# A state-space and mixture-of-experts block: up weights loaded behind the gate weights, all input statistics ahead of the recurrence, and every fourth product with C on GpSimd

**Trace summary.** The page is one execution under the profiler, slowest core; times in us unless marked ns, Lnnn a source line. Parts: engine busy times, 40 slices in busy tenths (PEclk is TensorE's granted clock), DMA queues, the critical chain, the costliest instruction groups (busy, mean ns, idle before and its releaser), DMA issues.

```text
span 410.7 us, 6893 instructions
## 1 busy us (share of the span) xinstructions
PE 337.8 (82%) x2244; PEld 292.7 (71%) x2244; DVE 334.3 (81%) x674; ACT 315.5 (77%) x591; POOL 288.1 (70%) x322
## 2 busy tenths in 40 slices
PE   6756832589998988976789999798899999999992
PEld 6655621459787867755668777587788887999992
DVE  4398823997999999999889999998889999994340
ACT  3796407786997995889679889997799879884853
POOL 4276942993778988679876965987647688738355
PEclk9997755686999999989989999999899999999998
DMA  7196890029540000098200009750000000000000
GB/s 203 51 290 221 271 343 12 0 67 347 203 195 15 3 0 2 9 346 360 113 0 15 1 6 283 308 242 2 2 0 2 1 3 0 27 1 2 27 2 26
DMA packets 16292, 41.07 MB, mean 100 GB/s; under 512 B 1632, under 2 KB 11040, under 8 KB 13568
## 3 DMA queue, kind: packets, MB, share of 16 engines
q1 hardware_dynamic: 16256, 40.63, 28.0%
HBM read 39.32 MB, written 1.31 MB: 99 GB/s over the span
## 4 chain that ended last, share of the span: by engine, by line
PE 23%; POOL 19%; DVE 17%; ACT 15%; issue 11%; DMA 7%; SPq 6%; POOLq 0%; DVEq 0%; ACTq 0%
PE shared L632 12%; DVE da L1028 10%; POOL dbx L1258 6%; PE shared L716 5%; SPq L544 5%; DMA ring<-up_t 3%; POOL dbx L1264 3%; ACT da L828 3%; ACT L828 3%; PE y_ps L624 2%; DMA bc_scratch<-dbl 2%; PE shared L754 2%; DVE ring L1062 2%; POOL ffn_sum L1275 2%; DVE hc L1049 2%
## 5 line engine op out<-in xcount | busy, mean ns | idle before, releaser
L1028 DVE TENSOR_TENSOR_SCAN da<-da,dbx 128x256 f32<-128x256 f32 (+1 forms) x128 | 118.9, 951 | 16.9 <-ACT da L828 16.3
L828 ACT ACTIVATE da<-dt,a_neg 128x256 f32<-128x256 f32 (+1 forms) x192 | 97.2, 541 | 18.6 <-DVE hc L1049 10.9
L624 PE MATMUL y_ps<-ident,hc 128*128 128x128 f32 x512 | 83.9, 296 | 32.9 <-DVE hc L1052 23.3
L624 PEld LDWEIGHTS y_ps<-ident,hc 128*128 128x128 f32 x512 | 64.1, 151 | 50.5 <-DVE hc L1052 27.3
L1264 POOL TENSOR_TENSOR dbx<-u,bc 128x1024 f32<-128x1024 f32 x31 | 73.3, 2368 | 22.2 <-DVE da L1028 12.5
L1258 POOL TENSOR_TENSOR dbx<-u,bc 128x1024 f32<-128x1024 f32 x32 | 76.1, 2379 | 17.7 <-DVE da L1028 17.4
L632 PE MATMUL shared<-x2t_hi,ffn_hi 128*128 128x256 f32 (+1 forms) x216 | 78.2, 362 | 8.9 <-ACT ring L842 4.3
L716 PE MATMUL shared<-down_sb,ring 128*128 128x128 f32 x576 | 72.6, 276 | 3.7 <-DVE ring L1062 2.1
L716 PEld LDWEIGHTS shared<-down_sb,ring 128*128 128x128 f32 x576 | 68.3, 192 | 6.7 <-issue 3.2
L632 PE MATMUL shared<-x2t_hi,ffn_lo 128*128 128x256 f32 (+1 forms) x216 | 71.1, 329 | 0.0
L632 PE MATMUL shared<-x2t_lo,ffn_hi 128*128 128x256 f32 (+1 forms) x216 | 70.9, 328 | 0.0
(11 more groups left out here) (144 smaller groups left out, 488.5 us busy)
## 6 DMA issues: line engine op xcount, KB each, us to landing
bc<-bc_scratch SPq DMA_DIRECT2D x18, 1024.0 KB, 7.7
bc<-bc_scratch SPq DMA_DIRECT2D x24, 512.0 KB, 9.1
bc<-bc_scratch SPq DMA_DIRECT2D x8, 256.0 KB, 4.9
ring<-gate_t SPq DMA_DIRECT2D x1, 1152.0 KB, 10.5
down_sb<-down_t SPq DMA_DIRECT2D x1, 1152.0 KB, 12.4
ring<-up_t SPq DMA_DIRECT2D x1, 1152.0 KB, 13.0
x<-x_in SPq DMA_DIRECT2D x3, 256.0 KB, 4.3
ring<-conv_t SPq DMA_DIRECT2D x1, 512.0 KB, 4.5
```

Source lines behind the costliest of these rows:

```text
L624: final = nc.tensor.matmul(y_ps[:, i * P:(i + 1) * P], hc[:, m % 2, i * P:(i + 1) * P], ident[:], is_transpose=True, start=False, stop=(n ...
L828: final = nc.scalar.activation(da[m % DA_RING][:, i * size:(i + 1) * size], dt[:, rot(s, c), pass_tokens(p)], ACT.Exp, scale=a_neg[:, c, n ...
L1028: final = nc.vector.tensor_tensor_scan(da[m % DA_RING][:, cols_i], da[m % DA_RING][:, cols_i], dbx[:, m // 2 % 2, m % 2, cols_i], carry[:, ...
```

**Old kernel.**

| what | us |
|---|---|
| median of three runs (lowest to highest) | 415.57 (412.07 to 419.53) |
| the profiled execution, its time | 412.51 |
| span of its profile | 410.7 |
| busy: TensorE (PE) | 337.8 (82%) |
| busy: VectorE (DVE) | 334.3 (81%) |
| busy: ScalarE (ACT) | 315.5 (77%) |
| busy: GpSimd (POOL) | 288.1 (70%) |
| mean granted clock of TensorE | 0.925 of full |

**Reference program.**

```python
def attn(x):                       # on layernorm(x)
    xs, z = split(x @ W_in)
    xc = silu(causal_conv(xs, conv_w) + conv_b)         # 4 taps
    dbl = xc @ W_x
    dt = softplus(dbl[..., :64] @ W_dt + b_dt)
    Bm, Cm = dbl[..., 64:80], dbl[..., 80:96]
    dA = exp(dt[..., None] * -exp(A_log))
    dBx = (dt * xc)[..., None] * Bm[:, :, None, :]
    def step(h, inp):              # over tokens
        dA_t, dBx_t, C_t = inp
        h = dA_t * h + dBx_t
        return h, einsum('bdn,bn->bd', h, C_t)
    y = scan(step) + xc * D_param
    return (y * silu(z)) @ W_out

def ffn(x):                        # on layernorm(x)
    comb = softmax(top2(x @ router_w.T + expert_bias))  # placed by expert
    expert_out = (silu(x @ ew_gate.T) * (x @ ew_up.T)) @ ew_down.T   # 8 experts
    return shared_expert(x) + sum(comb * expert_out)

x = x + layernorm(attn(layernorm(x)))
out = x + layernorm(ffn(layernorm(x)))
```

**Modification.** The raw up weights get a place of their own: three quarters behind the gate weights, one quarter in `ffn_one`. Their loads are issued directly behind the gate weights' load, and no longer wait for the gate weights' split. The statistics of all input chunks, and their reciprocal deviations, are made before the step loop. In 30 of the 128 steps (7, 11, ... 123) the scan writes to `states` in SBUF and GpSimd, not VectorE, multiplies by C; the waits on `hc` are counted on two semaphores. All tables of ticks and the order of the PSUM banks are rewritten to fit; of these only a few lines are shown.

```diff
+UP_PART = (SPLITS // 2 - 1) * SPLIT_COLS
...
+ON_POOL = (7, 11, 15, 19, 23, 27, 31, 35, 39, 43, 47, 51, 55, 59, 63, 67, 71, 75, 79, 83, 87, 91, 95, 99,
+           103, 107, 111, 115, 119, 123)
...
-    "split": (193, 257, 258, 289, 385, 450, 545, 674),
+    "split": (257, 289, 291, 292, 321, 449, 450, 545),
-    "stats_a": (-210, -190, -1, 257, 1042),
+    "stats_a": (-210, -190, -1000, -1000, -1000),
+    "weigh": (259, 386, 513, 643, 770, 897, 1026, 1157, 1283, 1412, 1537, 1666, 1793, 1922, 2050, 2179, 2305, 2433,
+              2561, 2689, 2817, 3009, 3073, 3202, 3330, 3457, 3588, 3715, 3841, 3970),
...
-    "up_w": (2,),
...
+def weighed_by_pool(m):
+    return sum(k <= m for k in ON_POOL)
 def tiles_of(b):
...
         hc = sb("hc", [P, 2, TOKENS])
+        states = sb("states", [P, TOKENS])
         yd = sb("yd", [P, HALVES, TOKENS])
...
-        ffn_raw = flat_work[:, 0:FFNS * D_FF]
-
-        bn = {k: sb(f"bn_{k}", [P, TILES, 6]) for k in "abcf"}
-        mv = {k: sb(f"mv_{k}", [P, TILES, 2]) for k in "abcf"}
-        ve = {k: sb(f"ve_{k}", [P, TILES]) for k in "abcf"}
-        rs = {k: sb(f"rs_{k}", [P, TILES]) for k in "abcf"}
-        minus_mean = {k: sb(f"minus_mean_{k}", [P, TILES]) for k in "abcf"}
+        gate_raw = flat_work[:, 0:FFNS * D_FF]
+        up_raw = flat_work[:, FFNS * D_FF:FFNS * D_FF + UP_PART]
...
             cols_i = slice(at, at + SPLIT_COLS)
-            return ffn_hi[:, w, cols_i], ffn_lo[:, w, cols_i], ffn_raw[:, cols_i]
+            raw = (gate_raw[:, cols_i] if w == 0 else up_raw[:, cols_i] if at < UP_PART else up_rest)
+            return ffn_hi[:, w, cols_i], ffn_lo[:, w, cols_i], raw
...
         block = ctx.enter_context(nc.Block())
+        def wait_weighed(eng, m):
+            if weighed_by_pool(m) < m + 1:
+                eng.wait_ge(hc_ready, m + 1 - weighed_by_pool(m))
+            if weighed_by_pool(m):
+                eng.wait_ge(hc_pool, weighed_by_pool(m))
         @block.sync
         def _(sp):
...
-                    sp.wait_ge(hc_ready, D_STATE * (first_pass(s) - 1) + r1)
+                    wait_weighed(sp, D_STATE * (first_pass(s) - 1) + r1 - 1)
                 for i in range(2):
                     sp.dma_start(bc[:, i, r0:r1, cols_k],
                                  bc_scratch[s, i, r0:r1, cols_k].rearrange("(a n) t -> a n t", a=1)
                                  .to_broadcast([P, r1 - r0, cols_k.stop - cols_k.start])).then_inc(bc_loaded[i][j], 16)
-            def load_ffn(i):
-                sp.dma_start(ffn_raw, (gate_t, up_t)[i].rearrange("d e f -> d (e f)")).then_inc(ld_ffn[i], 16)
+            def load_ffn():
+                up = up_t.rearrange("d e f -> d (e f)")
+                sp.dma_start(gate_raw, gate_t.rearrange("d e f -> d (e f)")).then_inc(ld_ffn[0], 16)
+                sp.dma_start(up_raw, up[:, 0:UP_PART]).then_inc(ld_ffn[1], 16)
+                sp.dma_start(up_rest, up[:, UP_PART:]).then_inc(ld_ffn[1], 16)
             sp.dma_start(x[:, 0, 0:2], x_in[0][:, 0:2]).then_inc(ld_first_x, 16)
             sp.dma_start(conv_raw, conv_t.rearrange("(a k) c -> a k c", a=1)
...
                 for j in range(len(PIECES)):
                     if (k := SP_TICKS.at(f"bc{j}", g)) is not None:
                         load_bc(k, j)
-                if SP_TICKS.at("up_w", g) is not None:
-                    sp.wait_ge(ffn_w_ready, SPLITS // 2)
-                    load_ffn(1)
                 if (b := SP_TICKS.at("out", g)) is not None:
                     sp.wait_ge(out_ready, b + 1)
                     sp.dma_start(out[BLOCKS[b][0]][:, tile_slice(b)],
...
                                          start=(i == 0), stop=False, skip_group_check=True)
-                pe.wait_ge(hc_ready, m + 1)
+                if m in ON_POOL:
+                    pe.wait_ge(hc_pool, weighed_by_pool(m))
+                else:
+                    pe.wait_ge(hc_ready, m + 1 - weighed_by_pool(m))
...
                 if m >= DA_RING:
-                    act.wait_ge(hc_ready, m - DA_RING + 1)
+                    k = m - DA_RING
+                    if k in ON_POOL:
+                        act.wait_ge(scanned, k + 1)
+                    else:
+                        act.wait_ge(hc_ready, k + 1 - weighed_by_pool(k))
...
                     hi, lo, raw = split_piece(i)
-                    act.wait_ge(ld_ffn[2 * i // SPLITS], 16)
+                    act.wait_ge(ld_ffn[2 * i // SPLITS], 32 if 2 * i >= SPLITS else 16)
...
                 taken_up = p >= 1 and carries(p - 1)
                 if taken_up:
                     dve.wait_ge(carried, carried_before(m - D_STATE) + 1)
+                if m in ON_POOL and weighed_by_pool(m - 1):
+                    dve.wait_ge(hc_pool, weighed_by_pool(m - 1))
                 size = (t1 - t0) * P
                 for i, c in enumerate(halves):
                     cols_i = slice(i * size, (i + 1) * size)
-                    final = nc.vector.tensor_tensor_scan(da[m % DA_RING][:, cols_i], da[m % DA_RING][:, cols_i],
+                    to = states if m in ON_POOL else da[m % DA_RING]
+                    final = nc.vector.tensor_tensor_scan(to[:, cols_i], da[m % DA_RING][:, cols_i],
                                                          dbx[:, m // 2 % 2, m % 2, cols_i],
                                                          carry[:, n, c:c + 1] if taken_up else 0.0,
                                                          ALU.mult, ALU.add)
                 final.then_inc(scanned, 1)
+                if m in ON_POOL and carries(p):
+                    dve.wait_ge(scanned, m + 1)
+                    nc.vector.tensor_copy(carry[:, n, :], half_view(states[:, 0:2 * size])[:, :, size - 1]
+                                          ).then_inc(carried, 1)
             def weigh(m):
...
                 dve.wait_ge(a_exp_ready, 1)
                 nc.vector.tensor_scalar(a_neg[:].rearrange("p c n -> p (c n)"), a_exp[:], -1.0, None,
                                         ALU.mult).then_inc(a_ready, 1)
+                first_stats(2)
                 dve.wait_ge(folded, 1)
                 nc.vector.tensor_copy(w_fold, half_view(y_ps[:])).then_inc(fold_ready, 1)
+                first_stats(3)
+                first_stats(4)
             def first_steps():
...
             for g in DVE_TICKS.span:
                 if (m := step_at(g)) is not None:
                     scan(m)
-                if (m := step_at(g - STEP // 2)) is not None:
+                if (m := step_at(g - STEP // 2)) is not None and m not in ON_POOL:
                     weigh(m)
...
+            def weigh(m):
+                p, n = divmod(m, D_STATE)
+                s, halves, t0, t1 = PASSES[p]
+                pool.wait_ge(scanned, m + 1)
+                for j, (r0, r1) in enumerate(PIECES):
+                    if r0 <= n < r1:
+                        pool.wait_ge(bc_loaded[1][j], 16 * (chunk_of(p) + 1))
+                pool.wait_ge(summed, m - 1)
+                size = (t1 - t0) * P
+                if len(halves) == 1:
+                    nc.gpsimd.tensor_tensor(hc[:, m % 2, :], states[:], bc[:, 1, n, :], ALU.mult).then_inc(hc_pool, 1)
+                else:
+                    nc.gpsimd.tensor_tensor(half_view(hc[:, m % 2, 0:2 * size]), half_view(states[:, 0:2 * size]),
+                                            bc[:, 1, n:n + 1, pass_tokens(p)].to_broadcast([P, HALVES, size]),
+                                            ALU.mult).then_inc(hc_pool, 1)
             def add_ffn(b, e):
                 tl = tile_slice(b)
                 wait_free(pool, "down", b, e)
...
                 nc.gpsimd.tensor_scalar(d_diag[:, c, :], ident[:], d_par[:, c:c + 1], None, ALU.mult).then_inc(diag_ready, 1)
+            for k, (s, t0, t1) in enumerate(CHUNKS):
+                if k >= 1:
+                    rstd("a", k, slice(s * TILES + t0, s * TILES + t1))
+                if k == 1:
+                    normalise("a", xn, s, chunk_tiles(k)).then_inc(xn_ready, 1)
             for g in POOL_TICKS.span:
                 if (m := step_at(g)) is not None and m >= 2 and m % 2 == 0:
                     inject(m)
+                if (i := POOL_TICKS.at("weigh", g)) is not None:
+                    weigh(ON_POOL[i])
                 if (f := POOL_TICKS.at("add", g)) is not None:
                     add_ffn(*divmod(f, FFNS))
                 if (k := POOL_TICKS.at("norm_a", g)) is not None:
-                    rstd("a", k, slice(*CHUNKS[k][1:]))
                     if k >= 2:
                         wait_full(pool, "xn", k - 1)
                     normalise("a", xn, CHUNKS[k][0], chunk_tiles(k)).then_inc(xn_ready, 1)
```

More of the change, by code:

```diff
@@ L49 @@
 SPLIT_COLS = 2 * FFNS * D_FF // SPLITS
+UP_PART = (SPLITS // 2 - 1) * SPLIT_COLS
 STEP = 32
+ON_POOL = (7, 11, 15, 19, 23, 27, 31, 35, 39, 43, 47, 51, 55, 59, 63, 67, 71, 75, 79, 83, 87, 91, 95, 99,
+           103, 107, 111, 115, 119, 123)
 PE_TABLE = {
[L57 to L66, removed]
[14 rows of a table removed]
```

(125 more changed lines are left out.)

**After the run.** Run time went down by 3.5%.

The changed kernel takes 398.39 us (median; 396.36 to 401.13) beside 413.82 us for the kernel before (median of four): a ratio of 0.9652, 95% interval 0.9572 to 0.9732. Its profiled execution took 396.36 us, with a span of 394.6 us.

The account below looks back on a forecast made before the run. It took ScalarE's early wait for the up weights, then a nearly full VectorE, and TensorE near the end, as the bounds. 415.6 - 11.5 (stall) - 3 (products) = 401 us, between 391 and 411.

Parts of the forecast that it names:

- The stall of 11.5 us goes, and everything slides forward: Early, at ScalarE's wait for the up weights: nearly all of VectorE's 11.5 us standstill goes, and all later work moves forward.
- The up weights were to land five to eight us behind the gates: Early loads: up weights sent right behind the gate weights arrive some five to eight us later, before the split needing them.
- The second chunk's loads were to be late without harm: Second chunk's store and loads, behind 1.15 MB more: a few us of delay, covered by the steps before that chunk.
- The products: 3 us for the whole recurrence: Thirty steps' products move from VectorE to GpSimd: 3 us of gain over the whole recurrence.
- The counts: Thirty products: 20 us off VectorE, 38 us onto GpSimd; in 80 us of the recurrence GpSimd about 76, VectorE about 71.
- nothing would be gained in the last 80 us: End of the kernel: TensorE, at 47.2 of 50 us near the end, limits the last 80 us anyway.
- The other side: Recurrence: GpSimd's product comes behind an injection, 30 steps lose half a us each, 15 us, about 419 us; slower 0.05.

**Why the prediction was right.**

**The main cause.** The gain is the early load of the up weights. Given alone to the kernel before, it brought the time from 415.9 to 401.3 us (ratio 0.964), and on a second chip to 400.2 us; with that load alone put back, the changed kernel took 416.3 us. The whole change takes 398.4 us, a ratio of 0.965. (With the load put back the stall was 19.3 us, longer than the 11.5 of the kernel before, and the passes behind it 4.1 us shorter; that the time is the same as before is chance. To the changed kernel the load is worth 18 us.)

**The stall of 11.5 us goes, and everything slides forward.** In the profiles this held to 0.2 us. In the kernel before ScalarE waited 15.2 us for the up weights, and VectorE stood still for 11.5. With the early load alone the first pass ended at 63.93 us instead of 75.56, and passes two to eight and the tail behind the last pass took 291.8 and 43.3 us, as before. Here a stop of the whole recurrence was worth its full length, and no other wait took its place.

**The up weights were to land five to eight us behind the gates.** They came sooner. In the changed kernel the gates and three quarters of the up weights landed near 38.7 us, and the last quarter at 41.5, 2.8 us behind. The conclusion stood, but not by much in the new order: the first split that needs the up weights went at 42.95 us, 1.4 us after they had come. Five to eight us behind the gates would have been 1 to 4 us too late for it. In the old order, with the early load alone, that split went at 50.88 us, 8.8 us after the last of them.

**The second chunk's loads were to be late without harm.** So they were: with the early load alone they were issued 3.9 us later, and nothing waited for them.

**The products: 3 us for the whole recurrence.** The counts held. GpSimd took 38 us for the 30 products (30 x 1.28), and VectorE's own products fell from 87.8 to 67.2 us. Between 120 and 200 us the forecast had GpSimd at 76 us and VectorE at 71; they were at 77.0 and 70.9, and GpSimd was the fullest engine. (34 products fall in that stretch, not 31; 8 of them moved, as forecast.) The gain of 3 us is neither confirmed nor refuted. On one chip the whole change took 398.2 us and the early load alone 400.2, so products, statistics and new order are worth 2 us together, and the intervals (0.955 to 0.964 and 0.960 to 0.968) overlap.

The profiles show where the products pay. In the fourth pass VectorE had been the only full engine, 31.7 of 32.4 us, with the others at 26.5 or less; that pass became 1.9 us shorter in every profile of the new order with the products on GpSimd; it took 33.2 us in the new order without them, and 33.4 with them in the old order: it took both. In the sixth pass, where ScalarE had 33.6 and VectorE 33.8 of 34.9 us, it took 34.9 us before and after. The third and eighth passes became 0.9 and 0.7 us longer. So of the 4.5 us by which the passes behind the first are shorter in the profile of the changed kernel, only a part returns elsewhere. 2.2 us lie in the seventh pass, which took 48.3 us at a granted clock of 1.00; another profile of the same kernel took 50.9 us there at 0.97, and the kernel before 50.4 at 0.97. That nothing would be gained in the last 80 us, which the forecast put down to TensorE, also held: the eighth pass and the tail together took 88.3 us before and 89.0 after.

The Trainium skill, "GPSIMD Engine Reference", section "Engine selection", calls GpSimd about twice as slow as VectorE on elementwise work with two inputs. The trace agrees: 1.28 us beside VectorE's 0.685 for the same 512 columns.

**The other side: GpSimd makes its product late, and TensorE and the next steps wait.** The forecast gave this half a us in each of the 30 steps, 15 us in all. It is real in the old order: with the products alone moved, the kernel took 427.1 us beside 415.9, 11.2 us more. Over half of that came in one pass, where the product stood on GpSimd behind the norm of the next sequence: TensorE waited 4.4 us for it, and the scans 3.5 us. So the loss was not spread evenly, as the forecast put it, and not due to a full engine, since GpSimd had 36.3 of 40 us there. In the changed order the same products cost nothing in all: with them put back on VectorE the changed kernel took 402.6 us (ratio 0.967 to the kernel before; 0.965 and 0.959 with them on GpSimd). The one named here still came 2.4 us after its scan, but TensorE had other work until then, and its longest wait for GpSimd in that pass was 1.4 us. That this is what saves the 11.2 us is read from one pass; which part of the new order does it, the earlier statistics or the other ticks, was not separated.

**The size.** The forecast had 401 us, from 415.6 - 11.5 - 3, and 398.4 came; that the sum came so close is in part luck. The load was worth more than its term, 14.5 us between medians on one chip and 15.7 on another, and the rest of the change less than its 3 us as far as can be told. Why the load gives 3 to 4 us more between medians than between the two profiles (11.7 us) is open. The profiled execution of the kernel before, 412.5 us, was one of its short ones, and none of the long ones was profiled. TensorE's mean granted clock does not settle it: of the two profiled executions with the early load alone, the one at 0.927 took 400.8 us and the one at 0.943 took 402.1.

**What to carry to other kernels.**

Here a wait in which the engine that paces the kernel stood still was worth its whole length, and moving the load that ends it gave nearly all of the gain: look for such a wait before balancing busy times. What moving work to the emptier engine brings is not told by the busy shares: look at what stands ahead of it in that engine's order, and at whether the engine that waits for it has other work until then. Here the same 30 products cost 11 us in one order and nothing in another. Judge a gain of 1% by timed runs on one chip, since two profiles of one kernel can differ as much: a pass of the kernel with the early load alone took 44.8 us in one profile and 48.8 in another, where the clock had dropped for 12 us.

**What the runs showed of the hardware.**

VectorE's copy of two columns of states (the carry) took 0.16 us from PSUM, but 0.17 to 1.55 us from `states` in SBUF. The timeline of the changed kernel, VectorE and GpSimd:

```profile
59.23 2.37 POOL L1311 TENSOR_TENSOR dbx<-u,bc 128x1024 f32<-128x1024 f32 x1
...
60.08 1.55 DVE L1072 COPY carry<-states 128x2 f32<-128x2 f32 x1
...
61.69 1.40 DVE L1065 TENSOR_TENSOR_SCAN da<-da,carry,dbx 128x256 f32<-128x256 f32 x2
```

The copy ends at 61.63 us, just as GpSimd's multiplication does (61.60): it was held until that ended, and the next scan with it. The other long one, 1.10 us, also ends with a GpSimd instruction (40.96 and 40.93 us). There are only seven such copies, 3.7 us in all, 2.6 us more than from PSUM (7 x 0.16). This is part of why VectorE's busy time fell by 13.8 us, although its products alone fell by 20.6.

The Trainium skill, "SBUF — State Buffer", section "Who interferes with whom", says that a VectorE copy between SBUF tensors can take the port pair that it shares with GpSimd, and that the later of the two then waits until the other has finished. These lines agree. Not every copy is held, though: one took 0.17 us (265.00 us) in the middle of a GpSimd operation on four columns (264.35 to 265.39).
